# Transposing one chunk ahead of the multiplication, in a click-through-rate kernel

## The edit

TensorE transposes chunk c+1 before it multiplies chunk c. Behind chunk 4 it transposes chunk 0 of the next tile before it multiplies chunk 4. VectorE's order follows: `scale_x` of the next chunk stands ahead of the column copies. The product of the one-hot matrix, which shared the bank of the transposed chunk, goes to the bank of `zT_ps`, except in the last tile.

```diff
--- before.py
+++ after.py
@@ -234,6 +234,10 @@
         logit_stored = sem("logit_stored")
         probs_ready = sem("probs_ready")
 
+        def lin_bank(t, buf):
+
+            return x_ps[buf][:, CP - 1, 0:HIS] if isinstance(t, int) and t == TILES - 1 else zT_ps[:, 0, 0:HIS]
+
         def load_stage(eng, q, body, s):
 
             at = (STAGES * q + s) * STAGE_ROWS
@@ -358,9 +362,6 @@
                 else:
                     pe.wait_ge(rows_in[slot][c], body * (16 * CF * BODY // 2) + (u // 2 + 1) * (16 * CF))
                 bank = x_ps[(slot * CHUNKS + c) % 2]
-                if c == 1 and not (isinstance(body, int) and body == 0 and u == 0):
-
-                    pe.wait_ge(col_summed, (body * BODY + u) * 2)
                 for j in range(row_pairs(c)):
                     k = CP * c + j
                     last = nc.tensor.transpose(bank[:, j, :], rows[:, slot, k, 1:1 + 2 * E], identity)
@@ -371,10 +372,12 @@
                 pe.wait_ge(xT_ready, t * CHUNKS + c + 1)
                 if not (first and c < 2):
                     pe.wait_ge(q_summed, t * CHUNKS + c - 1)
+                if c == 1 and not first:
+                    pe.wait_ge(col_summed, t * 2)
                 if c == CHUNKS - 1:
                     pe.wait_ge(one_hot_ready, (t + 1) * LO_PASSES)
                     for n in range(LO_PASSES):
-                        nc.tensor.matmul(x_ps[buf][:, CP - 1, 0:HIS], one_hot[:, n, :], col_lin_sb[:, n, :],
+                        nc.tensor.matmul(lin_bank(t, buf), one_hot[:, n, :], col_lin_sb[:, n, :],
                                          start=(n == 0), stop=(n == LO_PASSES - 1))
                     pe.wait_ge(col_scaled, t + 1)
                 for j in range(CP):
@@ -400,22 +403,22 @@
                                             start=(j == 0), stop=(j == HK - 1))
                 last.then_inc(y_ready, 1)
 
-            def tile(body, u):
+            def tile(body, u, next_body, next_u):
 
                 t, slot = body * BODY + u, u % 2
-                transpose_rows(body, u, 0)
+                transpose_rows(body, u, 1)
                 multiply(t, slot, 0)
-                transpose_rows(body, u, 1)
                 transpose_z(t - 1, 0)
+                transpose_rows(body, u, 2)
                 multiply(t, slot, 1)
-                transpose_rows(body, u, 2)
                 hidden(t - 1, 0)
+                transpose_rows(body, u, 3)
                 multiply(t, slot, 2)
-                transpose_rows(body, u, 3)
                 transpose_z(t - 1, 1)
+                transpose_rows(body, u, 4)
                 multiply(t, slot, 3)
-                transpose_rows(body, u, 4)
                 hidden(t - 1, 1)
+                transpose_rows(next_body, next_u, 0)
                 multiply(t, slot, 4)
 
             def warm(n):
@@ -470,21 +472,24 @@
 
             pe.wait_ge(const_in, 16)
             gram()
+            transpose_rows(0, 0, 0)
+            pe.wait_ge(gram_ready, 1 + CHUNKS)
             for c in range(CHUNKS):
-                transpose_rows(0, 0, c)
-                if c == 0:
-                    pe.wait_ge(gram_ready, 1 + CHUNKS)
+                if c < CHUNKS - 1:
+                    transpose_rows(0, 0, c + 1)
+                else:
+                    transpose_rows(0, 1, 0)
+                    pe.wait_ge(col_lin_in, 16)
                 pe.wait_ge(w1_in[c], 16)
-                if c == CHUNKS - 1:
-                    pe.wait_ge(col_lin_in, 16)
                 multiply(0, 0, c, first=True)
             pe.wait_ge(w23_in, 32)
             with pe.Fori(0, BODIES - 1) as i:
-                for u in range(1, BODY):
-                    tile(i, u)
-                tile(i + 1, 0)
+                for u in range(1, BODY - 1):
+                    tile(i, u, i, u + 1)
+                tile(i, BODY - 1, i + 1, 0)
+                tile(i + 1, 0, i + 1, 1)
             for u in range(1, BODY - 1):
-                tile(BODIES - 1, u)
+                tile(BODIES - 1, u, BODIES - 1, u + 1)
             last_tile(BODIES - 1, BODY - 1)
 
         @block.vector
@@ -549,8 +554,8 @@
                                                    col_t[:, :], ALU.mult, ALU.mult,
                                                    accum_out=parts[:, slot, COL_TSQ:COL_TSQ + 1]).then_inc(col_summed, 1)
                     dve.wait_ge(hi_copied, t + 1)
-                    nc.vector.scalar_tensor_tensor(x_ps[buf][:, CP - 1, 0:HIS], hi_iota_sb[:, :], hi_now[:, slot:slot + 1],
-                                                   x_ps[buf][:, CP - 1, 0:HIS], ALU.is_equal, ALU.mult,
+                    nc.vector.scalar_tensor_tensor(lin_bank(t, buf), hi_iota_sb[:, :], hi_now[:, slot:slot + 1],
+                                                   lin_bank(t, buf), ALU.is_equal, ALU.mult,
                                                    accum_out=parts[:, slot, COL_LIN:COL_LIN + 1]).then_inc(col_summed, 1)
 
             def sum_lin(t, slot, c):
@@ -616,7 +621,6 @@
             def last_tile(t, slot):
 
                 nth = t // 2
-                scale_x(t, slot, 0)
                 leave(t - 1, 1 - slot, CHUNKS - 1)
                 affine_1(t - 1, 1 - slot)
                 copy_columns("last2", nth, slot, 2)
@@ -650,28 +654,28 @@
             def tile(t, nth, slot, next_nth):
 
                 name = f"col{slot}"
-                scale_x(t, slot, 0)
                 leave(t - 1, 1 - slot, CHUNKS - 1)
                 affine_1(t - 1, 1 - slot)
+                scale_x(t, slot, 1)
                 copy_columns(name + "c", nth, slot, 2)
-                scale_x(t, slot, 1)
                 leave(t, slot, 0)
+                scale_x(t, slot, 2)
+                relu(t - 1, 0)
                 match_keys(t, nth, slot)
-                relu(t - 1, 0)
                 copy_columns(name + "d", nth, slot, 3)
-                scale_x(t, slot, 2)
                 leave(t, slot, 1)
+                scale_x(t, slot, 3)
+                affine_2(t - 1)
                 copy_columns(name + "e", nth, slot, 4)
-                affine_2(t - 1)
                 copy_columns(name + "f", nth, slot, 5)
-                scale_x(t, slot, 3)
                 leave(t, slot, 2)
+                scale_x(t, slot, 4)
+                relu(t - 1, 1)
                 copy_columns(name + "g", nth, slot, 6)
-                relu(t - 1, 1)
                 copy_columns(name + "h", nth, slot, 7)
                 scale_columns(t, slot)
-                scale_x(t, slot, 4)
                 leave(t, slot, 3)
+                scale_x(t + 1, 1 - slot, 0)
                 copy_columns(name + "a", next_nth, 1 - slot, 0)
                 finish(t - 1, 1 - slot)
                 copy_columns(name + "b", next_nth, 1 - slot, 1)
@@ -752,16 +756,18 @@
             dve.wait_ge(col_step, 2)
             nc.vector.tensor_copy(hi_all[:, :], hi_raw[:, :]).then_inc(col_step, 1)
             dve.wait_ge(col_step, 3)
-            for c in range(CHUNKS):
-                if c == CHUNKS - 1:
-                    dve.wait_ge(col_in, 32)
-                    for g in range(COL_GROUPS):
-                        copy_columns(f"first{g}", 0, 0, g)
-                    match_keys(0, 0, 0)
-                    scale_columns(0, 0)
-                scale_x(0, 0, c)
-                if c:
-                    leave(0, 0, c - 1)
+            scale_x(0, 0, 0)
+            scale_x(0, 0, 1)
+            for c in range(CHUNKS - 1):
+                leave(0, 0, c)
+                if c < CHUNKS - 2:
+                    scale_x(0, 0, c + 2)
+            dve.wait_ge(col_in, 32)
+            for g in range(COL_GROUPS):
+                copy_columns(f"first{g}", 0, 0, g)
+            match_keys(0, 0, 0)
+            scale_columns(0, 0)
+            scale_x(1, 1, 0)
             for g in range(COL_AHEAD):
                 copy_columns(f"second{g}", 0, 1, g)
             with dve.Fori(0, PAIR_LOOPS) as i:
```

## The program it belongs to

```python
embed_x = emb_table[idx] * sv                       # (16384, 39, 64), sv: gate of field and element
trans = einsum('bfi,foi->bfo', embed_x, Wt) + bt
sum_f = trans.sum(axis=1)
fm = 0.5 * sum(sum_f * sum_f - (trans * trans).sum(axis=1), axis=-1)
lin = lin_table[idx].sum(axis=1) + lin_bias
h = embed_x.reshape(B, 39 * 64)
for W, b, g, be in three layers of width 400:
    h = relu((h @ W + b) * (BN_INV * g) + be)
return sigmoid(lin + fm + h @ Wout + bout)
```

## Where the time went without the edit

| | before |
|---|---|
| time, median of 3 | 5979.52 us (5978.73 to 5982.88) |
| the profiled execution | 5976.53 us, span 5974.7 us |
| PE (TensorE matmul) busy | 4259.8 us (71%) |
| DVE (VectorE) busy | 3835.7 us (64%) |
| POOL (GpSimd) busy | 4400.0 us (74%) |
| granted TensorE clock, mean | 0.868 |

### Profiler output for the unedited kernel

How to read it: one execution, slowest core, us unless ns; L and a number is a source line. 1 busy time by engine, 2 the same in 40 slices (tenths; PEclk the granted TensorE clock), 3 DMA queues, 4 the chain that set the end, 5 groups by cost and what they waited for, 6 DMA issues and landing times.

```text
span 5974.7 us, 139570 instructions
## 1 busy us (share of the span) xinstructions
PE 4259.8 (71%) x16396; PEld 2604.6 (44%) x16396; DVE 3835.7 (64%) x22820; ACT 1.9 (0%) x3; POOL 4400.0 (74%) x4664
## 2 busy tenths in 40 slices
PE   4776777767777777676777767776777777777777
PEld 3443444444444444444444444444444444444444
DVE  3665676666666666666666666766666666666666
ACT  0000000000000000000000000000000000000000
POOL 7777777777777777777777777777777777777773
PEclk7888898888888888888888888988889888888888
DMA  5222222222222222222222222222222222222220
GB/s 158 30 33 32 31 33 33 33 32 32 33 32 32 32 32 33 33 32 31 32 34 32 32 31 33 33 33 32 31 34 33 32 32 32 32 32 33 32 32 16
DMA packets 228322, 209.47 MB, mean 35 GB/s; under 512 B 130228, under 2 KB 152084, under 8 KB 226772
## 3 DMA queue, kind: packets, MB, share of 16 engines
q0 software_dynamic: 149120, 155.38, 16.9%
q1 hardware_dynamic: 49088, 29.58, 5.5%
q10 hardware_dynamic: 28948, 13.74, 4.2%
HBM read 197.90 MB, written 0.39 MB: 33 GB/s over the span
## 4 chain that ended last, share of the span: by engine, by line
SPq 40%; ACTq 18%; issue 17%; DMA 11%; DVE 8%; PE 4%; DVEq 3%; ACT 0%
SPq L265 30%; ACTq L265 15%; DMA rows<-hw_table 10%; SPq L260 8%; ACTq L260 4%; DVE col_rows L513 3%; DVEq L510 2%; PE h_ps L382 2%; DVE xT L500 1%; DVE q_ps L543 1%; PE y_ps L399 1%; PE x_ps L366 1%; DVE y_ps L580 1%; DVE y_ps L582 1%; PE q_ps L384 0%
## 5 line engine op out<-in xcount | busy, mean ns | idle before, releaser
L328 POOL DMA_INDIRECT rows<-table,index x4660 | 4399.8, 944 | 1499.8 <-issue 1382.6
L382 PE MATMUL h_ps<-w_sb,xT 128*128 128x465 f32 x5120 | 2699.0, 611 | 991.6 <-DVE xT L500 989.9
L513 DVE COPY col_rows<-col_sb 128x1 f32 x16384 | 1931.5, 154 | 1002.1 <-issue 994.1
L384 PEld LDWEIGHTS q_ps<-wt_sb,xT 128*128 128x128 f32 x5120 | 1049.1, 205 | 1159.4 <-issue 1159.4
L382 PEld LDWEIGHTS h_ps<-w_sb,xT 128*128 128x128 f32 x5120 | 856.6, 208 | 1123.0 <-issue 651.7
L384 PE MATMUL q_ps<-wt_sb,xT 128*128 128x128 f32 x5120 | 1040.8, 287 | 0.0
L500 DVE TENSOR_TENSOR xT<-x_ps,gate_sb 128x512 f32<-128x512 f32 (+1 forms) x640 | 425.6, 665 | 855.8 <-PE x_ps L366 639.1
L399 PE MATMUL y_ps<-w_sb,hT 100*128 100x400 f32 x2048 | 841.6, 560 | 18.5 <-DVE hT L597 17.2
L366 PE MATMUL x_ps<-const_sb,rows 128*128 128x128 f32 x2432 | 391.1, 283 | 642.9 <-DMA rows<-hw_table 642.9
L366 PEld LDWEIGHTS x_ps<-const_sb,rows 128*128 128x128 f32 x2432 | 293.5, 146 | 655.1 <-DMA rows<-hw_table 592.7
L399 PEld LDWEIGHTS y_ps<-w_sb,hT 100*128 100x128 f32 x2048 | 418.9, 215 | 307.4 <-issue 92.9
(11 more groups left out here) (78 smaller groups left out, 805.0 us busy)
## 6 DMA issues: line engine op xcount, KB each, us to landing
rows<-hw_table ACTq DMA_DIRECT2D x13056, 0.3 KB
rows<-hw_table SPq DMA_DIRECT2D x13056, 0.3 KB
rows<-table,index POOLq DMA_INDIRECT x4660, 3.4
keys<-col_keys SPq DMA_DIRECT2D x128, 128.0 KB
col_sb<-col_table ACTq DMA_DIRECT2D x1, 6500.0 KB, 35.6
w_sb<-w SPq DMA_DIRECT2D x5, 928.0 KB, 40.0
rx_sb<-rx SPq DMA_DIRECT2D x1, 2457.0 KB, 43.5
col_stage<-col_index SPq DMA_DIRECT2D x128, 0.5 KB
```

Of the source, the lines that this page charges most:

```text
L328: pool.indirect_dma_start(rows[:, slot, f // 2, f % 2 * EW:(f % 2 + 1) * EW], None, table, bass.IndirectOffsetOnAxis(ap=index[:, slot, f:f ...
L382: nc.tensor.matmul(h_ps[slot][:, 0:H2], xT[:, buf, j, :], w1_sb[:, k, :], start=(k == 0), stop=(k == PAIRS - 1))
L384: last = nc.tensor.matmul(q_ps[buf][:, j, :], xT[:, buf, j, :], wt_sb[:, k, :], start=True, stop=True)
L513: last = nc.vector.tensor_copy(col_rows[:, s:s + 1], col_sb[:, bass.ds(at, 1)])
```

## Forecast, written ahead of the run

The prediction took GpSimd to bound the steady part. From 5979.5 us it subtracted 12 for the last tiles and 10 for the start, and added 3 for the later release: about 5960 us, range 5922 to 6005.

## Timing with the edit

The kernel needs nearly the same time, 0.43% more.

The changed kernel takes 6005.27 us (median of 6 runs, 6003.52 to 6006.71) against 5979.63 us for the kernel before in the same comparison. The ratio is 1.0043, with a 95% interval of 1.003 to 1.0056. So it is slower by 0.4%, about 26 us, where 5960 us had been forecast, in a range of 5922 to 6005.

The account below looks back on a forecast made before the run.

Parts of the forecast that it names:

- GpSimd bounds the steady part: Steady tiles: GpSimd's gathers and the fixed gaps between them set the pace, 5782 of 5974.7 us, about 45.2 us per tile.
- the later release shifts the phase once: After a late fetched row: the later buffer release shifts GpSimd's phase once, not in every tile, costing 3 us.
- the other side, 6035 us: Fetch queues: a third of the 6.6 us delay stays at each of 36 waits, adding 80 us; slower by over 0.2%: 0.24.
- the start gains: First tile: tile 2's chunk-3 index is freed before the column copies, and GpSimd and fetch-queue waits shrink, saving 10 us.
- VectorE's and TensorE's ping-pong goes, 12 us at the end: Last four or five tiles: TensorE no longer waits for VectorE's scaling of the chunk just transposed, saving about 12 us.

## Looking back

### Why the prediction was wrong

**What caused the slowdown.** The loop of the row-by-row fetches sets the steady pace, and the change put more work between the arrival of late rows and the release of their buffer. A fetch queue starts on tile t+2 only when the chunk-4 index of tile t is written; 41 times in the changed kernel it started within 1 us of that index. At the tiles that gate it, the delay from the transposes of chunk 4 to the index grew from 14.7 to 21.6 us. Most of that is VectorE's: a ReLU, two column groups and the scaled columns, which it used to do while the rows were still missing, now stand behind the late chunk. Part is TensorE's: the multiplication of chunk 3 now stands behind the transposes of chunk 4 too, and the next tile's transposes stand ahead of the multiplication of chunk 4. When only VectorE's order was altered, with TensorE's pipelined order and the new bank left in place, the delay fell to 16.9 us (2.2 us of its growth stayed), a body of 16 tiles from 737.4 to 733.2 us (733.9 before the change), and the time from 6005.27 to 5978.96 us, level with the kernel before (ratio 1.0005, 0.9995 to 1.0014).

**How the 30 us between the two profiled executions add up.** Bodies of 16 tiles, start to start of the SyncE queue: the first takes 737.1 us instead of 725.1 (+12.0). The next six take 4409.6 us instead of 4389.6 (+20.0). What follows the start of the last gather is 7.5 us shorter, and the remaining 6 us lie almost all in the last body, before that gather. Of the first body's 12 us the moved column copies account for about 5 (see the start, below); what the other 7 are was not isolated.

**Step "GpSimd bounds the steady part": wrong, and it misled the rest.** Gathers and gaps do fill 5782 of 5974.7 us, but its remaining waits were slack. In the changed kernel, making the one-hot matrix ahead of a ReLU again, as before, cut GpSimd's busy time from 4430.3 to 4399.2 us, and the kernel took 6006.99 us, no less. In the kernel before, the opposite move added 15 us of busy time, and the kernel took 5978.15 us against 5979.06. A busy share near the top was read as the bound, although the engine waited 135 times on an index. What wrote that index late was the thing to ask.

**Step "the later release shifts the phase once": this is the step that failed.** The prediction put the delay after a late row at about 20 us, which was close to the 21.6 us measured, but priced its effect at 3 us for the whole run. It recurs: in the steady bodies alone it came to 20 us. The queue has little room for it. In the changed kernel SyncE issues fetches for 675 of a body's 737 us (51.6 us for each of ten tiles, 26.5 us for each of six; 695 of 734 us before), and it waits for the index at five or six places in it.

**Step "the other side, 6035 us": right in kind, too dear in its price.** It let a third of the delay stay at each of 36 waits, 80 us. Instead a body grew by 3.5 us, and in one place: from the start of its 0th tile to that of its 3rd it took 134.8 us instead of 130.4, while from the 3rd to the 15th, with four gated starts, it took 561.3 us instead of 561.0. At the four tiles that gate those starts the delay grew by 7.1 us, but the time from the start of their own fetch to their transposes fell by 6.3 us (72.0 to 65.7). At the 1st tile, which gates the start of the 3rd, the delay grew by 6.6 us, and that time fell by 2.6 us only (64.4 to 61.8). The packets of the trace show the difference. Before the change the queue was backed up when the 3rd to 15th tile's fetches began: their first row arrived 10.2 us after its issue, in the changed kernel 3.8 us. At the 0th tile it was 1.4 us already, so a later start there costs time. With the VectorE order altered the stretch to the 3rd tile took 131.5 us; with a later release put into the kernel before, 135.4. That the backlog is the reason why four stretches lost nothing fits these rows; no run changed the backlog alone.

**Step "the start gains": wrong in sign.** The index of tile 2's chunk 3 was to be free ahead of the first tile's column copies. But those eight groups used to be done while VectorE waited for tile 0's fetched rows, and now followed behind them: its longest wait for a transposed chunk is 43.1 us, and 19.9 us with the copies put back. Of GpSimd's waits the longest went from 8.1 to 24.6 us. With the copies alone put back the kernel took 5999.17 us, so this step cost about 6 us where 10 us had been counted as a gain.

**Step "VectorE's and TensorE's ping-pong goes, 12 us at the end": right in kind.** TensorE's wait for scaled chunks fell from 989.9 us to less than 110. The prediction put the time from one chunk-4 index to the next at 38 to 39 us, 42.7 before. In the last five tiles it was 38.6, 43.7, 38.4, 37.9 and 44.1 us; in the kernel before 40.9, 43.7, 41.3, 41.0 and 43.8 us. So the forecast value came true in three of them, but from 41 us and not from 42.7, and two tiles won nothing: 8 us together, of 12 forecast. The part from the start of the last gather on fell from 75.6 to 68.1 us. In the steady part it bought nothing, as forecast; TensorE then waited longer for fetched rows (642.9 to 975.8 us).

**TensorE's clock is not the cause.** The mean granted clock fell from 0.868 to 0.848, but in the slowest run of all, 6039.97 us, it was 0.873, and in the one that is level with before, 0.856. Over these four runs it is lower the longer TensorE waited for fetched rows: 135.2 us at 0.873, 642.9 us at 0.868, 870.7 us at 0.856, 975.8 us at 0.848.

### What to carry to other kernels

When several producers feed a ring of buffers, follow the release: list the starts of each producer and look for those that come right behind a semaphore, in the same places of every period. The time from "the late input arrives" to "its buffer is released" is on that loop, so work that can be done while the input is missing belongs ahead of the wait, and pipelining an engine across that wait is paid for there. How much is paid depends on what the queue has in hand: here 7 us more of delay cost nothing where its rows already arrived 10 us late, and 4 us where they arrived at once. An engine at nearly full occupation that still waits now and then can be slack: give it back some time and see whether its waits just grow.

### What the runs showed of the hardware

Gathers issued by GpSimd can be stretched by VectorE. An indirect DMA that normally takes 0.94 us on GpSimd took up to 1.46 us when VectorE ran two one-hot compares, a mask and column copies back to back on SBUF. Putting a ReLU that reads PSUM between the mask and the copies cut the gathers over 0.97 us from 95 to 24; moving that ReLU ahead of the compares in the kernel before raised them from 34 to 80. All eight kernels fall in line: 80 to 99 such gathers in the four with mask and copies back to back, 24 to 38 in the four without.

The Trainium skill states in "GPSIMD Engine Reference", section 8, "Key points", that GpSimd shares its SBUF interfaces with VectorE and that contention comes with VectorE instructions in a 2-port mode or with two SBUF inputs. The counts above are compatible with such a contention; the traces do not name the mode of an instruction. Why a single operation between them makes the difference was not tried.

A queue that issues row after row falls behind. With one 260-byte row about every 0.38 us (48.6 us for 128, the mean of the changed kernel), a row of the SyncE queue arrived 0.9 to 1.4 us after its issue when the queue had paused before it, and up to 15.5 us after it late in a long stretch, in means over five bodies. In the kernel before, where that was more common, the issue of 128 took 49.9 us in the mean and up to 54.2 us.
